# Mixer steps at other slots, token transposes in the small PSUM bank, and head products as one bf16 pass over 128 stacked rows

### What is the reference?

```python
xn = rmsnorm(layernorm(x)) * w_norm                      # 512 features
proj = einsum('bld,td->blt', xn, W_in)                   # z 1024, xi 1024, dt 16, B 256, C 256
xi = silu(conv4(xi)); dt = softplus(dt + dt_bias)
x_mean = xi.reshape(b, l, 16, 64).mean(-1)
h_t = exp(dt * A)_t * h_(t-1) + (dt * x_mean)_t * B_t    # scan over the tokens
y = sum over 16 states of h * C                          # (b, l, 16 heads)
y = einsum('blh,ih->bli', y, W_h2i)                      # heads to inner: 16 -> 1024
out = einsum('bli,di->bld', y * silu(z), W_out)          # 1024 -> 512
x = x + (layernorm(x) + out)
x = x + attention(layernorm(x), ctx);  x = x + experts(layernorm(x))
```

### What was edited?

It moves most mixer steps of a batch two slots earlier (projection blocks now begin on even slots at m = 2), and it splits the ends: a batch's token transposes for the next batch go at m = 50, 52, 58 and 60 of the batch before, through the small bank `ps_t` instead of `acc`, and those of batch 0 go ahead of the loop. Statistics and normalisation of the next batch move from m = 53 to 61 to m = 4 to 10. Heads to inner was, for each of the 8 blocks of 128, one fp32 product over the 16 rows of the heads, in pairs at four row offsets. It becomes one bf16 product over 128 rows for each block: y (from a `state_sum` that now fills all 128 rows) is split into bf16 high, middle and low parts in `y_parts`, and W_h2i is split by GpSimd into three bf16 pieces which are stacked as rows of `wh2i` by six DMAs; two groups of 16 rows stay zero. The split of y takes two ScalarE copies and two VectorE subtractions. Of the 8 gates that multiply the result with silu(z), 4 stay on VectorE, and 4 become a ScalarE copy and a GpSimd product. Below, places where only a slot number moves are left out.

```diff
...
-    C_AT = (-23, -17, -15, -9)
-    ROWS_AT = (-21, -15, -13, -7)
-    STACK_AT = (-20, -14, -12, 1)
+    C_AT = (-24, -17, -15, -9)
+    ROWS_AT = (-22, -15, -13, -7)
+    STACK_AT = (-18, -14, -10, 1)
+    TURN_AT = (50, 52, 58, 60)
+    H2I_AT, OUT_AT = 85, 93
...
-        wh2i = sb("wh2i", [P, KI * P])
+        wh2i = sb("wh2i", [P, KI * P], BF16)
+        y_parts = sb("y_parts", [P, SEQ], BF16)
...
+        spare = prob[0:H, :, :, :].rearrange("p a b c -> p (a b c)")
+        w_heads, w_left = spare[:, 0:KI * P], spare[:, KI * P:2 * KI * P]
+        w_pieces = spare[:, 2 * KI * P:2 * KI * P + 3 * KI * P // 2].bitcast(BF16).rearrange("p (i c) -> p i c", i=3)
+        W_PART = (0, 1, 2, None, 0, 1, 0, None)
...
+        def bank(b, n):
+
+            return four[n % 4] if b == 0 else acc[(b + n) % 2][:, :]
+
+        H_BANK, OUT_BANK = GROUPS, GROUPS + KI
...
-            for i in range(4):
-                sp.dma_start(state_sum[:, :, 32 * i:32 * i + H], dram["state_sum"]).then_inc(s_rest, 16)
-            for i in range(4):
-                sp.dma_start(wh2i[32 * i:32 * i + H, :], dram["w_h2i"]).then_inc(s_rest, 16)
+            for i in range(8):
+                sp.dma_start(state_sum[:, :, H * i:H * i + H], dram["state_sum"]).then_inc(s_rest, 16)
+            sp.dma_start(w_heads, dram["w_h2i"]).then_inc(s_hload, 16)
...
+                    if m == 13 and b == 0:
+                        sp.wait_ge(s_hcut, 5)
+                        for i, p in enumerate(W_PART):
+                            if p is not None:
+                                sp.dma_start(wh2i[i * H:(i + 1) * H, :], w_pieces[:, p, :]).then_inc(s_hrows, 16)
...
+            def cut_head_weights():
+
+                pool.wait_ge(s_hload, 16)
+                nc.gpsimd.tensor_copy(w_pieces[:, 0, :], w_heads).then_inc(s_hcut, 1)
+                pool.wait_ge(s_hcut, 1)
+                nc.gpsimd.tensor_tensor(w_left, w_heads, w_pieces[:, 0, :], ALU.subtract).then_inc(s_hcut, 1)
+                pool.wait_ge(s_hcut, 2)
+                nc.gpsimd.tensor_copy(w_pieces[:, 1, :], w_left).then_inc(s_hcut, 1)
+                pool.wait_ge(s_hcut, 3)
+                nc.gpsimd.tensor_tensor(w_left, w_left, w_pieces[:, 1, :], ALU.subtract).then_inc(s_hcut, 1)
+                pool.wait_ge(s_hcut, 4)
+                nc.gpsimd.tensor_copy(w_pieces[:, 2, :], w_left).then_inc(s_hcut, 1)
+
+            def gate(b, i):
+
+                pool.wait_ge(s_icopy, 4 * b + i // 2 + 1)
+                nc.gpsimd.tensor_tensor(gated[i], th[:, i // 2 % 2, :], gated[i], ALU.mult).then_inc(s_gate_odd, 1)
...
-                if batch_at(slot, -26) is not None:
-                    attention_deviations(batch_at(slot, -26))
+                if batch_at(slot, -28) is not None:
+                    attention_deviations(batch_at(slot, -28))
                 if b < B:
-                    if m == 5:
+                    if m == 3:
...
+                    if m == 10 and b == 0:
+                        cut_head_weights()
+                    if 43 <= m <= 46:
+                        gate(b, 2 * (m - 43) + 1)
...
+                turned = four[j] if b == 0 else ps_t[:, :]
+                nc.vector.tensor_tensor(xnT[:, :, j * P:(j + 1) * P], turned.rearrange("p (k t) -> p k t", k=KD),
                                         wnorm[:, :, :].to_broadcast([P, KD, P]), ALU.mult).then_inc(s_xnT, 1)
...
             def gate(b, i):
-                dve.wait_ge(s_h2i, 4 * b + i // 2 + 1)
-                nc.vector.scalar_tensor_tensor(out=gated[i], in0=bank(b, i), scalar=0.5, in1=gated[i],
+                dve.wait_ge(s_h2i, KI * b + i + 1)
+                nc.vector.scalar_tensor_tensor(out=gated[i], in0=bank(b, H_BANK + i), scalar=0.5, in1=gated[i],
                                                op0=ALU.mult, op1=ALU.mult).then_inc(s_gate, 1)
+
+            def rest_y(b):
+
+                dve.wait_ge(s_yhigh, b + 1)
+                nc.vector.tensor_tensor(ysb[64:128, :], ps_t[64:128, :], y_parts[64:128, :], ALU.subtract
+                                        ).then_inc(s_yrest, 1)
+
+            def low_y(b):
+
+                dve.wait_ge(s_ymid, b + 1)
+                nc.vector.tensor_tensor(y_parts[96:128, :], ysb[96:128, :], y_parts[96:128, :], ALU.subtract
+                                        ).then_inc(s_ysb, 1)
 
             def add_x1(b, j):
                 dve.wait_ge(s_out, TB * b + j + 1)
                 slot = x1[:, b * TB + j, :]
-                nc.vector.tensor_tensor(slot, bank(b, j), slot, ALU.add).then_inc(s_x1, 1)
+                nc.vector.tensor_tensor(slot, bank(b, OUT_BANK + j), slot, ALU.add).then_inc(s_x1, 1)
...
+            for j in range(TB):
+                evacuate(0, j)
...
+                if b < B and 43 <= m <= 46:
+                    gate(b, 2 * (m - 43))
...
-                if m == 0 and 0 < b <= B:
-                    add_x1(b - 1, 3)
                 if b < B:
-                    if m == 0:
-                        evacuate(b, 0)
-                    if m == 1:
-                        evacuate(b, 1)
-                        evacuate(b, 2)
-                        evacuate(b, 3)
-                    if m == 4:
+                    if m == 2:
...
+                    if m == 40:
+                        rest_y(b)
+                    if m == 41:
+                        low_y(b)
+                    if m >= 29 and m % 2 == 1 and (m - 29) // 2 < 7:
+                        silu_z(b, (m - 29) // 2)
+                    if m == 42:
                         silu_z(b, 7)
-                    if m in (39, 40):
-                        scan(b, m - 39)
-                    if 44 <= m <= 47:
-                        gate(b, 2 * (m - 44))
-                        gate(b, 2 * (m - 44) + 1)
-                    if m in (52, 56, 60):
-                        add_x1(b, (m - 52) // 4)
+                    if m in (37, 38):
+                        scan(b, m - 37)
+                    if m in (50, 54, 58, 62):
+                        add_x1(b, (m - 50) // 4)
                     if b + 1 < B:
-                        if 53 <= m <= 56:
-                            statistics(b + 1, m - 53)
-                        if m == 57:
+                        if 4 <= m <= 7:
+                            statistics(b + 1, m - 4)
+                        if m == 8:
                             variances(b + 1)
-                        if m == 58:
+                        if m == 9:
                             inverse(b + 1)
-                        if 58 <= m <= 61:
-                            residual(b + 1, m - 58)
+                        if m in (9, 10):
+                            residual(b + 1, 2 * (m - 9))
+                            residual(b + 1, 2 * (m - 9) + 1)
+                        if m in TURN_AT:
+                            evacuate(b + 1, TURN_AT.index(m))
...
-                if b < B and m == 43:
+                if b < B and m == 40:
                     act.wait_ge(s_y, b + 1)
-                    nc.scalar.activation(ysb[:, :], ps_t[:, :], ACT.Copy).then_inc(s_ysb, 1)
+                    if b:
+                        act.wait_ge(s_h2i, KI * b)
+                    nc.scalar.activation(y_parts[:, :], ps_t[:, :], ACT.Copy).then_inc(s_yhigh, 1)
+                if b < B and m == 41:
+                    act.wait_ge(s_yrest, b + 1)
+                    nc.scalar.activation(y_parts[64:128, :], ysb[64:128, :], ACT.Copy).then_inc(s_ymid, 1)
+                if b < B and 43 <= m <= 46:
+                    i = 2 * (m - 43) + 1
+                    act.wait_ge(s_h2i, KI * b + i + 1)
+                    if i >= 5:
+                        act.wait_ge(s_gate_odd, 4 * b + (i - 4) // 2 + 1)
+                    elif i == 1:
+                        act.wait_ge(s_zs, KI * (b + 1))
+                    nc.scalar.activation(th[:, i // 2 % 2, :], bank(b, H_BANK + i), ACT.Copy, scale=0.5
+                                         ).then_inc(s_icopy, 1)
...
-                claim(s_ysb, b + 1)
+                claim(s_yrest, b + 1)
...
             def transpose_tokens(b, j):
                 pe.wait_ge(s_ln, TB * b + j + 1)
                 if b:
-                    pe.wait_ge(*((s_x1, TB * b - 1), (s_x1, TB * b), (s_xnT, TB * b + 1), (s_xnT, TB * b + 2))[j])
+                    claim(s_xnT, TB * b + j + 1)
+                turned = four[j] if b == 0 else ps_t[:, :]
                 for k in range(KD):
-                    ins = nc.tensor.transpose(bank(b, j)[:, k * P:(k + 1) * P], xt[:, j, k * P:(k + 1) * P],
-                                              ident[:, :])
+                    ins = nc.tensor.transpose(turned[:, k * P:(k + 1) * P], xt[:, j, k * P:(k + 1) * P], ident[:, :])
                 ins.then_inc(s_tr, 1)
 
             def bank_free(b, n):
...
                 i = n - back
                 if i < 0:
                     pe.wait_ge(s_xnT, TB * (b + 1))
+                    if b:
```

(118 more changed lines are left out.)

30 lines of the change are left out of this document (12 added, 18 removed).

### What does the profiler show before the change?

One profiled execution on the slowest core, in us unless ns is written; L12 is line 12 of the kernel. 1 busy time (PEld: TensorE's weight loads), 2 busy tenths in 40 slices (PEclk: granted clock), 3 DMA queues, 4 the chain that ended last, 5 costly groups with the idle time before them and its releaser, 6 DMA issues. The chain is left out here.

```text
span 1364.4 us, 14686 instructions
## 1 busy us (share of the span) xinstructions
PE 1247.9 (91%) x5077; PEld 514.4 (38%) x5078; DVE 683.2 (50%) x1115; ACT 467.0 (34%) x661; POOL 286.0 (21%) x435
## 2 busy tenths in 40 slices
PE   4989999998999999899999989999976999988992
PEld 2433434333334333333333333333333444443440
DVE  4634395656485546558564756767176222211220
ACT  2310233433554423445433544555410222121220
POOL 3011211210320211221120121110001444333431
PEclk9998999999999979899999999999988999989997
DMA  6321673103443102163300262000065566777564
GB/s 178 94 78 46 172 145 80 33 13 93 116 95 83 55 13 66 40 134 73 86 20 1 91 116 36 32 1 32 1 251 192 120 145 151 190 217 211 99 139 93
DMA packets 100640, 130.74 MB, mean 96 GB/s; under 512 B 14752, under 2 KB 74272, under 8 KB 98208
## 3 DMA queue, kind: packets, MB, share of 16 engines
q1 hardware_dynamic: 90048, 104.89, 28.6%
q0 software_dynamic: 10528, 25.03, 9.8%
HBM read 100.53 MB, written 33.16 MB: 98 GB/s over the span
## 5 line engine op out<-in xcount | busy, mean ns | idle before, releaser
L606 DVE TENSOR_REDUCE mx<-ps_m 128x2 f32<-128x1024 f32 x256 | 313.2, 1223 | 277.8 <-PE ps_m L1029 273.7
L752 ACT ACTIVATE prob<-ps_s 128x1024 f32<-128x1024 f32 x256 | 262.0, 1023 | 425.6 <-PE ps_s L1012 425.4
L956 PE MATMUL acc<-xnT,wring 128*128 128x512 f32 x560 | 279.2, 597 | 2.4 <-DVE xz L538 1.8
L1628 PE MATMUL ps_gu<-ring,xgT 128*128 x376 | 178.0, 596 | 3.5 <-DVE xgT L1472 2.5
L1012 PE MATMUL ps_s<-q_stack,k_stack 99*128 99x512 bf16 x512 | 157.4, 389 | 7.2 <-DMA q_stack<-mT 4.2
L1029 PE MATMUL ps_m<-k_stack,q_stack 96*128 96x512 bf16 x512 | 155.4, 385 | 5.6 <-DVE mx L606 5.2
L1472 DVE COPY xgT<-ps_x 128x512 f32<-128x512 f32 x47 | 32.5, 692 | 214.2 <-PE ps_x L1602 214.1
L1042 PE MATMUL ps_o<-prob,values 128*32 128x512 f32 x1024 | 138.8, 615 | 0.0
L956 PEld LDWEIGHTS acc<-xnT,wring 128*128 128x128 f32 x560 | 102.1, 190 | 66.4 <-issue 32.3
L1330 POOL DMA_INDIRECT sum_rows<-y,dest x47 | 74.4, 1584 | 183.0 <-DMA sum_rows<-y,dest 147.5
L1644 PE MATMUL ps_yy<-ring,hT 128*128 x188 | 93.8, 623 | 18.5 <-ACT hT L1512 18.5
(11 more groups left out here) (240 smaller groups left out, 1168.2 us busy)
## 6 DMA issues: line engine op xcount, KB each, us to landing
ring<-in_w_experts SPq DMA_DIRECT2D x16, 1536.0 KB, 10.3
wring<-in_w_in SPq DMA_DIRECT2D x80, 256.0 KB, 3.4
q_stack<-part_rows SPq DMA_DIRECT2D x96, 128.0 KB, 4.5
wring<-in_w_out SPq DMA_DIRECT2D x32, 256.0 KB, 2.8
part_rows<-part SPq DMA_DIRECT2D x20, 384.0 KB, 2.6
xt<-in_x SPq DMA_DIRECT2D x16, 256.0 KB, 3.5
k_stack<-part_rows SPq DMA_DIRECT2D x48, 64.0 KB, 3.3
xn_rows<-xt SPq DMA_DIRECT2D x3, 1024.0 KB, 4.2
```

The source lines that it names most:

```text
L606: nc.vector.tensor_reduce(mx[:, n % G, 2 * u:2 * u + 2], ps_m[:, :, :], AX.X, ALU.max).then_inc(s_max, 1)
L752: nc.scalar.activation(prob[:, slot % PROB, :, :], ps_s[:, :, :], ACT.Exp, scale=SCALE).then_inc(s_exp, 1)
L956: ins = nc.tensor.matmul(bank(b, n), weights, xnT[:, k, :], start=(k == 0), stop=(k == KD - 1))
L1628: ins = nc.tensor.matmul(ps_gu[p][:, :], xgT[:, p, k * P:(k + 1) * P], weights(own)[:, k * 2 * F:(k + 1) * 2 * F], start=(k == 0), stop=(k ...
```

### How long did it take before?

| what | value |
|---|---|
| time before, median of 3 runs | 1374.97 us (1373.78 to 1375.91) |
| the profiled execution's own time | 1366.45 us |
| its span in the profile | 1364.4 us |
| TensorE (PE) busy | 1247.9 us, 91% |
| VectorE (DVE) busy | 683.2 us, 50% |
| ScalarE (ACT) busy | 467.0 us, 34% |
| GpSimd (POOL) busy | 286.0 us, 21% |
| mean granted TensorE clock | 0.968 |

### What was predicted before the run?

TensorE was taken to bound the first phase outside the mixer's seams; 10 us idle time + 6 us head products + 10 us clock - 2 us given back = 24 us saved, so 1351 us, between 1337 and 1366.

### Faster or slower?

| | before | after |
|---|---|---|
| median | 1374.38 us (1373.32 to 1375.91) | 1335.58 us (1333.56 to 1337.56) |
| profiled execution, its own time | 1366.45 us | 1334.67 us |
| span in the profile | 1364.4 us | 1332.9 us |
| PE busy | 1247.9 us | 1224.7 us (92%) |
| DVE, ACT, POOL busy | 683.2, 467.0, 286.0 us | 686.2, 477.7, 309.6 us |

The account below looks back on a forecast made before the run.

Parts of the forecast that it names:

- Idle time: TensorE's waits in the mixer seams of the first phase, for gates and at token transposes: 10 of 16 us counted as saved.
- 2 us given back: Slots emptied at m = 62 to 1 let the chain of maxima show, taken as 2 us lost again.
- the 7.1 us at the head products: TensorE's wait at the head products, read as waiting for the gates, which were to be divided over two engines.
- The waits of the token transposes (4.4 and 4.3 us): Before the token transposes, TensorE waits for the last addition and for the evacuation of the two shared banks.
- Head products: Sixteen pairs at 1.07 us against at most 0.60 for two bf16 products: 7.5 us, 6 taken for y's longer split.
- The clock: At seams TensorE falls to 1.2 GHz; with stalls and 16-row fp32 head products gone, 10 of 15.5 us saved.
- The way to the other side: Short transposes and y's longer chain stall TensorE every batch, clock falls longer: about 1385 us; chance of slower 0.06.

### Why the prediction had the direction but not the size

**The main cause.** About half of what the trace shows is TensorE's clock. In the first phase the change took away 17.6 us that were lost to half clock, 9.2 us of idle time and 7.9 us of work; the second phase gave 3.2 us back. Of the 17.6 us, 9.8 lay at the head products (the products that spread y over the inner width), 4.8 where the token transposes stood, and 3.0 behind a wait on a DMA. What held the clock at the head products is that they now use 128 rows of the array instead of 16: with the changed kernel's products cut to 16 rows, and their number, length and waits left alone, the loss to the clock in the first phase was 20.1 us instead of 3.0, and the kernel took 1351.22 us instead of 1335.58. With fp32 products over 16 rows put back into the changed kernel it was 23.1 us, and the kernel took 1374.85 us.

**What bounds the kernel.** The prediction said that TensorE bounds the first phase outside the seams of the mixer, the stretches at its head products and token transposes. That holds but for one place: PE was busy for 936.5 of 1003.0 us before and for 911.0 of 968.3 us after, and nearly all falls of the clock and waits that went away lay in the seams. The exception is the DMA wait below, at 816 us, after the mixer of the last batch had ended.

**Idle time, forecast 10 us saved and 2 us given back.** Measured 9.2 us less in all, or about 10.7 with four records of products that the trace after lacks. The size is near; two readings were wrong or missing.

- The prediction put the 7.1 us at the head products down to the gates and counted on dividing the gates over two engines. They were not waits for the gates: line L556 of the kernel before is the last silu(z) on VectorE, for which the whole first pair waited, and for the gates (L561) the head products waited 0.2 us. After the change the first product no longer waits for that silu(z), only the second does, for 0.6 us in batches 1 to 3. The division of the gates removed no wait that the trace shows; with fp32 pairs in the changed kernel it added 9.6 us of waiting for the ScalarE copies.
- It did not see that 3.7 us of the old idle time was a wait on a DMA, for the row of maxima behind six larger transfers in one queue, with 3.0 us lost to the clock behind it. The moved stacking slots removed it; with them alone put back it was there again (3.53 us), with half clock behind it.

The waits of the token transposes (4.4 and 4.3 us) are gone, as forecast. The 2 us given back were expected where the chain of maxima shows, and the waits for it rose by 2.1 us (5.2 to 7.3); waits for the exponentials (2.7 to 5.3 us, about 1 us of it a missing record) and for the small bank while y is split (2.5 us) came on top.

**Head products, forecast 6 us.** Measured 7.9 us of work, or about 6.4 with the missing records. A product holds the array for 0.22 us after; a pair took 1.07 us before. The two fp32 products of a pair shared the array: over 128 rows a pair takes 1.83 us. The Trainium skill, page "TensorE: Matmul & The Clock Gate", section "Part 3: Packing small matmuls — row/col tiling", says that small products at different row positions run concurrently; these two numbers agree.

**The clock, forecast 10 of 15.5 us. This is the step that failed.** It was mis-sized in three ways. First, the 15.5 us came from three stretches of the trace, and 20.6 us were lost in the first phase: the stretches left out the end of the fall in batch 0 (1.9 us) and the one behind the DMA wait (3.0 us). Second, the prediction counted only 10 us as saved and gave no reason for leaving a third; the profiled pair shows 17.6. Third, it read its clock from one execution, which was a quick one: 1366.45 us at a mean clock of 0.968, where the other runs of that kernel took 1374 us in the middle, and 38 later ones had clocks of 0.953 to 0.968, in the middle 0.962. A clock lower by 0.006 over 1365 us is another 8 us, an estimate, which is about the size of the gap between the profiled difference of 31.8 us (1366.45 to 1334.67) and the median one of 38.8. So 17.6 to some 25 us stand where 10 stood.

The prediction named stalls and few rows together as what stands before a fall, and this was right. The 16-row bf16 products show that the rows alone can do it. Waits do it too. The Trainium skill, page "TensorE: Matmul & The Clock Gate", section "Why this matters for your kernels", traces falls of the clock to gaps in which TensorE is idle. That agrees with the head products alone on the old schedule, where half clock followed waits of 3.5 us, and with the DMA wait; but idle time does not account for all falls here, and the measurement decides: with 16-row bf16 products the clock fell in batches 1 and 2, where no wait at them was above 0.63 us. Nor does either condition bring a fall each time: with the same products and the same waits the clock of the kernel before held in batches 1 and 3 of its trace and fell in batch 2. What decides this is open.

**The second phase.** It took 3.2 us more, though none of its code changed; its length varied between 361.4 and 366.3 us over the traces. The prediction had no term for it.

**The way to the other side.** The prediction feared that the longer chain from y would stall TensorE and lower the clock. In the change it cost 2.5 us of waits and no fall, but the danger is real: with the bf16 head products on the old slots TensorE waited 10.6 us for the split of y in three batches, and only 7.8 us were gained.

**What the sum hid.** The terms were added as if each belonged to one part of the change. They do not. The new head products alone gained 7.8 us; the rest of the change without them gained 1.0 us (1374.85 beside 1375.9); together they gained 38.8. Without the new slots the split of y is exposed. Without the new products the fp32 pairs wait for the ScalarE copies (9.6 us), and 16 rows beside those waits lower the clock in all four batches (23.1 us lost). The exact share of each part in that interaction was not separated further.

### What carries over to other kernels?

Where TensorE is the limit, look at the granted clock in windows of 10 us and not at its mean: 0.968 hid stretches of 20 us at half clock. At such a stretch look for products that use few rows, and for waits; stack what the free rows can carry (here the parts of a bf16 split) so that more of the array is used. A longer chain that this needs must be given slots of its own, and in a shared DMA queue the small transfer that an engine waits for should be issued ahead of the large ones.

### What did the runs show of the hardware?

- Rows with zero weights did not let the clock fall: fp32 products with 112 of 128 weight rows zero kept it at 1.00 through the head products of batches 1, 2 and 3, with the same 1.91 us wait ahead of them; over ten executions the mean clock was 0.973 to 0.977, where products over 16 rows had 0.955 to 0.966. Such a pair also holds the array longer (1.83 us for 1.07), and no run separates the zero rows from that.
- Cutting a bf16 product of 512 columns from 128 rows to 16 did not shorten it (records of 0.37 to 0.39 us at full clock in both), but in three of four batches the clock fell from 2.4 to 1.2 GHz at these products, and the attention products beside them went from 0.60 to 1.03 us for two.
- The fall differs from run to run of the same kernel: the four executions with 16-row bf16 products took 1340.07 to 1352.43 us, at mean clocks of 0.976 to 0.967. It also differs from batch to batch in one trace, with the same products and waits.
- Full rows do not protect from a wait: behind 3.5 us of idle time two bf16 products beside 128-row head products took 1.06 us instead of 0.60.
